# A mixture-of-experts stage redone in two halves of the nodes, with adding scatters in place of a combine

**Trace summary.** One profiled execution on the slowest core, in us unless ns is written; L12 is line 12 of the kernel. 1 busy time (PEld: TensorE's weight loads), 2 busy tenths in 40 slices (PEclk: granted clock), 3 DMA queues, 4 the chain that ended last, 5 costly groups with the idle time before them and its releaser, 6 DMA issues. The chain is left out here.

```text
span 6042.0 us, 102768 instructions
## 1 busy us (share of the span) xinstructions
PE 4875.7 (81%) x24229; PEld 3274.9 (54%) x24230; DVE 3814.0 (63%) x6903; ACT 2626.7 (43%) x6588; POOL 3246.1 (54%) x3698
## 2 busy tenths in 40 slices
PE   0889999979999999999996677777777777249970
PEld 0434455558888888888885444322222226226640
DVE  8987566658888888888885666455555544412224
ACT  1677877756666666666663333100000001012220
POOL 1677777767677777676672000277777770320016
PEclk7999999989999999999998789899999995569995
DMA  6555677767777777777777234267777772243337
GB/s 260 217 204 226 247 275 278 276 218 253 254 253 254 252 253 254 254 252 253 253 248 252 87 133 150 94 209 209 209 209 209 209 189 62 95 167 115 115 114 230
DMA packets 402789, 1252.40 MB, mean 207 GB/s; under 512 B 64748, under 2 KB 78272, under 8 KB 401856
## 3 DMA queue, kind: packets, MB, share of 16 engines
q0 software_dynamic: 219200, 721.66, 36.7%
q1 hardware_dynamic: 120192, 296.02, 13.5%
q10 hardware_dynamic: 63360, 234.32, 12.0%
HBM read 843.99 MB, written 407.76 MB: 207 GB/s over the span
## 5 line engine op out<-in xcount | busy, mean ns | idle before, releaser
L1472 POOL DMA_INDIRECT p_got<-table_b,p_index x880 | 836.5, 951 | 926.1 <-ACT p_index L1462 652.4
L824 POOL DMA_INDIRECT p_got<-table_a,p_words x880 | 911.7, 1036 | 588.3 <-DMA p_words<-rows 281.5
L1500 PE MATMUL p_ps_a<-p_got,p_hot 128*128 128x512 f32 x1760 | 833.1, 618 | 305.0 <-DMA p_got<-table_b,p_index 219.8
L361 POOL DMA_INDIRECT rows<-p_stage,p_index x784 | 808.4, 1031 | 410.7 <-issue 341.2
L852 PEld LDWEIGHTS p_ps_a<-p_hot,p_m 128*128 128x128 f32 x5280 | 728.9, 192 | 232.9 <-issue 0.6
L887 ACT ACTIVATE p_hot<-p_hot,p_words 128x128 f32<-128x128 f32 x2640 | 820.1, 389 | 14.4
L385 PE MATMUL p_ps_w<-p_wf,p_h 128*128 128x512 f32 x1568 | 819.1, 603 | 0.0
L937 DVE SCALAR_TENSOR_TENSOR p_sums<-p_sums,edge_keep,p_ps_a 128x1024 f32 x441 | 564.7, 1280 | 348.0 <-PE p_ps_a L855 346.6
L1500 PEld LDWEIGHTS p_ps_a<-p_got,p_hot 128*128 128x128 f32 x1760 | 325.4, 194 | 812.4 <-issue 740.1
L855 PE MATMUL p_ps_a<-p_hot,p_m 128*128 128x128 f32 x5280 | 734.5, 276 | 0.0
L852 PE MATMUL p_ps_a<-p_hot,p_m 128*128 128x128 f32 x5280 | 732.3, 275 | 0.0
(11 more groups left out here) (297 smaller groups left out, 7225.5 us busy)
## 6 DMA issues: line engine op xcount, KB each, us to landing
p_words<-rows ACTq DMA_DIRECT2D x440, 520.0 KB, 4.0
rows<-p_zeros SPq DMA_DIRECT2D x98, 520.0 KB, 2.7
packed<-p_zeros SPq DMA_DIRECT2D x53, 512.0 KB, 7.7
p5b_rows<-packed SPq DMA_DIRECT2D x106, 256.0 KB, 2.6
results<-p5b_y SPq DMA_DIRECT2D x106, 256.0 KB, 2.0
agg<-p_sums SPq DMA_DIRECT2D x49, 512.0 KB
p_agg<-agg SPq DMA_DIRECT2D x49, 512.0 KB, 4.8
p_got<-table_a,p_words POOLq DMA_INDIRECT x880
```

What stands on the lines that cost most here:

```text
L361: nc.gpsimd.indirect_dma_start(out=io["rows"], out_offset=bass.IndirectOffsetOnAxis(ap=index[:, k, c:c + 1], axis=0), in_=stage[:, k, c, : ...
L824: nc.gpsimd.indirect_dma_start(out=got[:, u, c, :], out_offset=None, in_=io["table_a"], in_offset=bass.IndirectOffsetOnAxis(ap=words[:, u, ...
L1472: nc.gpsimd.indirect_dma_start(out=got[:, k, c, :], out_offset=None, in_=io["table_b"], in_offset=bass.IndirectOffsetOnAxis(ap=index[:, k, ...
L1500: nc.tensor.matmul(ps_a[:, g, :], hot[:, u % 2, c, :], got[:, u, c, :], start=(c % 2 == 0), stop=(c % 2 == 1)).then_inc(spent, 1)
```

**Old kernel.**

| | us |
|---|---|
| time before, median of 3 (lowest to highest) | 6045.26 (6043.62 to 6047.65) |
| the profiled execution: its own time | 6043.78 |
| its span in the profile | 6042.0 |
| first instruction of `route` (VectorE memset) | at 5015.86 |
| first and last scatter to `packed` | at 5216.20 and 5339.02 |
| first expert tile on TensorE | at 5354.45 |
| first index copy of `combine` | at 5864.49 |
| last vector instruction of `combine` | at 6033.61 |

**Task.**

```python
def _L1_ffn_ref(x, router_w, router_b, W1, b1, W2, b2):
    ...
    logits = xf @ router_w + router_b
    probs = jax.nn.softmax(logits, axis=-1)
    sel_w, sel_idx = jax.lax.top_k(probs, TOP_K)              # TOP_K = 2, 8 experts
    sel_w = sel_w / (jnp.sum(sel_w, axis=-1, keepdims=True) + 1e-09)
    comb = jnp.zeros((n, N_EXPERTS), dtype=xf.dtype)
    comb = comb.at[jnp.arange(n)[:, None], sel_idx].add(sel_w)
    h = jnp.einsum('nd,edf->nef', xf, W1) + b1[None]
    h = jax.nn.gelu(h, approximate=False)
    y = jnp.einsum('nef,efd->ned', h, W2) + b2[None]
    return jnp.einsum('ne,ned->nd', comb, y)
...
x = x + _L0_gnn_ref(_layernorm(x, axis=-1), ...)
x = x + _L0_ffn_ref(_layernorm(x, axis=-1)[None], ...)[0]
x = x + _L1_gnn_ref(_layernorm(x, axis=-1), ...)
x = x + _L1_ffn_ref(_layernorm(x, axis=-1)[None], ...)[0]
```

**Patch.** The nodes are split in two halves (tiles 0 to 24 and 25 to 48), and each expert has a region of its own for each half in a new array `moe`, so that a place is known as soon as the batch is counted. The router ranks, counts and scatters batch by batch, from a ring of three buffers. A row in `moe` carries its eight weights and its node's number. Tiles start at the region's first row; the last tile of a region is shifted back over rows that a former tile has, and those rows get weight 0. Rows before a region's start are fillers with distinct nodes and weight 0. The output gets `acc` first; `expert_tiles` then takes 112 tiles, the two halves in turn, copies the tile's first-layer weights on VectorE, makes the hidden layer already turned, weights the result on ScalarE, and GpSimd adds it to the output rows by an indirect DMA with `compute_op=add`. An adding DMA waits for the one before it of the same half. `combine`, `packed` and its zeros are gone.

```diff
...
+MOEW = D + N_EXP + 2
+HALF_T = (NB + 1) // 2
+CAP = HALF_T * P + P
+HALF_R = N_EXP * CAP + 2 * P
+NH, NH1 = ((2 * t * P + N_EXP * (P - 1)) // P for t in (HALF_T, NB - HALF_T))
+MT = NH + NH1
+assert MT % 8 == 0 and NH == NH1 + 2
...
-                for n in range((i - 1) * CLEAR, min(i * CLEAR, NT // 2)) if i else ():
-                    sp.dma_start(io["packed"][n * 2 * P:(n + 1) * 2 * P, :].rearrange("(p j) w -> p (j w)", j=2),
-                                 zeros[:]).then_inc(cleared, 16)
...
-            sp.wait_ge(cleared, 16 * (NT // 2))
...
+        RB = 3
...
+            for i in range(NBATCH):
+                sp.dma_start(io["out"][i * TB * P:(i + 1) * TB * P, :].rearrange("(t p) d -> p t d", p=P),
+                             acc[:, i * TB:(i + 1) * TB, :]).then_inc(x3_out, 16)
+            sp.wait_ge(empty_ok, 1)
+            for h in range(2):
...
+            def scatter(i, s):
+                pool.wait_ge(rows_ok, i + 1)
+                pool.sem_inc(passed, 1)
                 for j in range(TB):
-                    scatter(j, i * TB + j + 1)
-            for j in range(TB):
-                pool.wait_ge(scattered[j], 32 * NBATCH)
+                    for k in range(2):
+                        nc.gpsimd.indirect_dma_start(
+                            out=io["moe"], out_offset=bass.IndirectOffsetOnAxis(ap=at[:, s, k, j:j + 1], axis=0),
+                            in_=rows[:, s, j, :], in_offset=None).then_inc(scattered[s], 16)
+            for i in range(NBATCH):
+                scatter(i, i % RB)
+            for k in range(RB):
+                pool.wait_ge(scattered[k], 16 * 2 * TB * len(range(k, NBATCH, RB)))
...
+            def counts(i):
+                pe.wait_ge(picked_ok, i + 1)
+                flat = picked_h[:].rearrange("p t e -> p (t e)")
+                nc.tensor.matmul(ps_c[:, 0, 0:TB * E], tri_h[:], flat, start=True, stop=False, skip_group_check=True)
+                for h, a, b in parts(i):
+                    for j in range(a, b - 1):
+                        n = b - 1 - j
+                        nc.tensor.matmul(ps_c[:, 0, (j + 1) * E:b * E].rearrange("p (t e) -> p t e", e=E), ones_h[:],
+                                         picked_h[:, j:j + 1, :].to_broadcast([P, n, E]), start=False,
+                                         stop=b == TB and j == b - 2, skip_group_check=True)
+                for h, a, b in parts(i):
+                    for j in range(a, b):
+                        mm = nc.tensor.matmul(ps_c[:, 1, h * E:(h + 1) * E], ones_h[:], picked_h[:, j, :], start=j == a,
+                                              stop=j == b - 1, skip_group_check=True)
+                mm.then_inc(summed, 1)
...
+            for i in range(NBATCH):
+                t, s = i * TB, i % RB
                 for j in range(TB):
                     b = j % 2
                     pe.wait_ge(xn_ok, t + j + 1)
                     pe.wait_ge(xT_ok, ONE + t + max(j - 1, 0))
                     for k in range(4):
-                        mm = nc.tensor.transpose(ps_t[:, b, k * P:(k + 1) * P], xn[:, j, k * P:(k + 1) * P], ident)
+                        mm = nc.tensor.transpose(ps_t[:, b, k * P:(k + 1) * P], rows[:, s, j, k * P:(k + 1) * P], ident)
                     mm.then_inc(turned, 1)
                     if j == 0:
                         pe.wait_ge(kept, ONE + i)
                     if j:
                         logits(pe, nc, xT_ok, ONE + t + j, ps_l, xT, rw, j - 1, logits_ok)
                 logits(pe, nc, xT_ok, ONE + t + TB, ps_l, xT, rw, TB - 1, logits_ok)
...
+                if i:
+                    counts(i - 1)
+                for h in range(2):
+                    if i == FIRST_OF[h] + 1:
+                        rank_others(h)
+                    if i == FIRST_OF[h] + 2:
+                        name_fillers(h)
+            counts(NBATCH - 1)
...
         @block.scalar
         def _(act):
-            with act.Fori(0, NBATCH) as i:
-                norms.root(act, i + 1)
+            def shares(i):
+                act.wait_ge(shifted, i + 1)
+                nc.scalar.activation(prob[:], prob[:], ACT.Exp).then_inc(exp_ok, 1)
+            for i in range(NBATCH):
+                act.wait_ge(var_ok, i + 1)
+                nc.scalar.activation(small[:, 4, :], small[:, 0, :], ACT.Sqrt).then_inc(std_ok, 1)
+                if i:
+                    shares(i - 1)
                 for j in range(TB):
                     act.wait_ge(turned, ONE + i * TB + j + 1)
                     act.wait_ge(logits_ok, ONE + i * TB + max(j - 1, 0))
                     nc.scalar.copy(xT[:, j % 2], ps_t[:, j % 2, :].rearrange("p (k n) -> p k n", k=4)).then_inc(xT_ok, 1)
-            act.wait_ge(shifted, 1)
-            nc.scalar.activation(prob[:], prob[:], ACT.Exp).then_inc(exp_ok, 1)
+            shares(NBATCH - 1)
...
+            def measure(i):
                 for j in range(TB):
...
+                    nc.vector.bn_stats(stats[:, j, :], row_of(i * TB + j)).then_inc(stats_ok, 1)
+                dve.wait_ge(stats_ok, (i + 1) * TB)
                 for j in range(TB):
...
+                    last = nc.vector.bn_aggr(mv[:, j, :], stats[:, j, :])
+                link(last)
+                nc.vector.tensor_scalar(small[:, 0, :], mv[:, :, 1], EPS, None, ALU.add).then_inc(var_ok, 1)
+            def normalise(i):
+                s = i % RB
+                v, r, t, scale, std = (small[:, k, :] for k in range(5))
+                dve.wait_ge(var_ok, i + 1)
+                dve.wait_ge(std_ok, i + 1)
+                link(nc.vector.reciprocal(r, std))
+                link(nc.vector.tensor_tensor(t, r, r, ALU.mult))
+                link(nc.vector.tensor_tensor(t, t, v, ALU.mult))
+                link(nc.vector.tensor_scalar(t, t, -0.5, 1.5, ALU.mult, ALU.add))
+                link(nc.vector.tensor_tensor(scale, r, t, ALU.mult))
+                if i >= RB:
+                    dve.wait_ge(scattered[s], 16 * 2 * TB * (i // RB))
+                for j in range(TB):
+                    nc.vector.tensor_scalar(rows[:, s, j, 0:D], row_of(i * TB + j), mv[:, j, 0:1], scale[:, j:j + 1],
+                                            ALU.subtract, ALU.mult).then_inc(xn_ok, 1)
...
+            def shift(i):
+                dve.wait_ge(logits_ok, ONE + (i + 1) * TB)
+                nc.vector.tensor_tensor(prob[:], ps_l[:, 0:TB * E].rearrange("p (j e) -> p j e", j=TB),
+                                        rb[:].to_broadcast(over), ALU.add).then_inc(kept, 1)
+                dve.wait_ge(kept, ONE + i + 1)
+                link(nc.vector.tensor_reduce(red[:, 0, :], prob[:], AX.X, ALU.max))
+                nc.vector.tensor_tensor(prob[:], prob[:], each(0), ALU.subtract).then_inc(shifted, 1)
+            def choose(i):
...
+                dve.wait_ge(exp_ok, i + 1)
+                link(nc.vector.tensor_reduce(red[:, 1, :], prob[:], AX.X, ALU.add))
+                link(nc.vector.reciprocal(red[:, 2, :], red[:, 1, :]))
+                link(nc.vector.tensor_tensor(prob[:], prob[:], each(2), ALU.mult))
+                nc.vector.tensor_tensor(cmp24, other, mine_p, ALU.is_gt)
+                link(nc.vector.tensor_tensor(cmp4, other, mine_p, ALU.is_equal))
+                link(nc.vector.tensor_tensor(cmp[:], cmp[:], lower[:].to_broadcast([P, TB, E * E]), ALU.mult))
+                link(nc.vector.tensor_tensor(cmp[:], cmp[:], cmp2[:], ALU.add))
+                link(nc.vector.tensor_reduce(rank[:], cmp4, AX.X, ALU.add))
+                nc.vector.tensor_scalar(picked_h[:], rank[:], 2.0, None, ALU.is_lt).then_inc(picked_ok, 1)
+                for h in range(2):
...
+            turns = [0, 0]
+            def send(i):
+                s = i % RB
+                for k in range(2):
+                    last = nc.vector.tensor_scalar(chosen[:, k], rank[:], float(k), None, ALU.is_equal)
+                link(last)
...
+                dve.wait_ge(summed, i + 1)
+                for h, a, b in parts(i):
+                    now, then = turns[h] % 2, (turns[h] + 1) % 2
+                    turns[h] += 1
+                    last = nc.vector.tensor_tensor(place[:, a:b], ps_c[:, 0, a * E:b * E].rearrange("p (t e) -> p t e", e=E),
+                                                   base[:, h, now:now + 1, :].to_broadcast([P, b - a, E]), ALU.add)
+                    nc.vector.tensor_tensor(base[:, h, then, :], base[:, h, now, :], ps_c[:, 1, h * E:(h + 1) * E], ALU.add)
+                link(last)
+                for k in range(2):
+                    last = nc.vector.tensor_tensor(valued[:, k], chosen[:, k], place[:], ALU.mult)
+                link(last)
+                link(nc.vector.tensor_reduce(place_f[:], valued[:], AX.X, ALU.add))
+                nc.vector.tensor_copy(at[:, s], place_f[:]).then_inc(rows_ok, 1)
...
+            measure(0)
+            normalise(0)
+            for i in range(NBATCH):
+                if i < NBATCH - 1:
```

(203 more changed lines are left out.)

406 lines of the change are left out of this document (164 added, 242 removed).

**Effect.** New time over old: 0.952, so faster.

| | us |
|---|---|
| before, median of 4 (lowest to highest) | 6046.45 (6043.62 to 6052.44) |
| after, median of 4 (lowest to highest) | 5755.52 (5754.5 to 5759.34) |
| ratio after to before, with its 95% interval | 0.952 (0.9509 to 0.9531) |
| span of the profiled execution, before and after | 6042.0 and 5753.0 |

The account below looks back on a forecast made before the run. The change was taken to act on the last 1026 us: router, expert tiles and combine. Savings of 65 + 17 + 168 + 5 us, less about 20, gave about 235 us: 5810 us predicted, range 5735 to 5930.

Parts of the forecast that it names:

- The combine: Stage after the tiles, 178 us from first index copy to end: goes, less about 10 us for the last adding scatter.
- The router: Router up to the first tile: scatters run under longer batches of about 32 us; about 275 us in all, 65 us saved.
- The strongest way to the other side: Expert tiles: adding scatters taking 14 us to land make a tile 7 us, the time about 6105 us; slower given 0.07.
- The tiles: Expert tiles: 112 at 4.35 us, 490 us in all, without the turn of hidden rows; 15 to 20 us saved.
- The worry of the prediction, twice as many weight loads: Expert tiles: each loads twice as many weights, set against losing the hidden rows' turn, within the estimated 4.35 us a tile.
- The copy of the weights on VectorE: Expert tiles: VectorE's new weight copy, about 1 us, fits in the estimated tile time.
- The zeros: Node layers: zeroing `packed` leaves them, at most 10 us saved, entered as 5 us in the sum.
- The charge of 20 us for starting long straight-line code: Taken off the summed saving of 255 us: about 20 us lost to starting long straight-line code.

**Why the prediction was right, and which of its terms were mis-sized.**

**The main cause.** The kernel lost 291 us (6046.5 to 5755.5) because moving the experts' results to the output went from a stage of its own to the background of the expert tiles. The old combine took 177.5 us; left are 11.7 us from the last add's issue to the end. With the adding scatters left out altogether the kernel took 5741.8 us, only 13.8 us less than with them, and its tiles ran at the same pace, TensorE busy 100 of 100 us. The second cause is the router, whose scatters now run under its batches: 338.6 us became 273.1. The lengths of these two stretches are read from the traces; no run put the old combine or the old router back alone.

**The combine: 168 us forecast, 166 found.** The prediction gave the stage's 178 us less about 10 us for a last scatter. That step was right.

**The router: 65 us forecast, 65.5 found, partly by luck.** The prediction said that batches would get longer, since VectorE waits for counts that TensorE makes behind the next batch's logits, and only then measures the batch after. That is what the trace has: 28.9 us a batch where no tables or fillers fall in it, 31.4 us on average, against 21.3 before. With the statistics alone moved ahead of that wait a batch took 23.3 us and the kernel 5725.0 us, 30.5 us less. So the mechanism was right. That the sum hit is luck: it was 275 us and came out at 273.1 because two errors cancelled. A batch was priced at 32 us (9 to the first normalised rows, 4 to the first copy, 19 of logits and counting) and had 8.2, 3.8 and 16.9, so seven of them came to 202 us and not 224. The tables and fillers between the first batch and the last took the 15 us given for all of them. For the rest, the longer first batch, what follows the last batch's logits, the last scatters and the change of stage, the sum left 36 us, and it took 56. (338.6 less 275 is 64, not 65; that changes nothing.) The scatters of a batch are 18 us of GpSimd and fit in it; GpSimd waits for VectorE's places and not the other way. TensorE's granted clock stayed at 0.50, 1.2 GHz, in the router before and after, and was 1.00, 2.4 GHz, in the tiles of both.

**The strongest way to the other side: it did not happen, but it was the right place to look.** The nodes are split in two halves whose tiles alternate, and the prediction's danger was the rule that one adding scatter of a half has to land before the next of that half may go: at 14 us from release to landing the stage would have taken 785 us. The trace has 1.58 us of issue and a median landing of 4.8 us, against a slot of 7.9 us (two tiles of 3.94 us). With both halves in one chain the adds were 5.9 us apart, TensorE fell to 74 us busy in 100, and the kernel took 5969.2 us in one run, 213.7 us more. So without the alternation about three quarters of the gain would be gone, and with it each add has some 2 us to spare. The Trainium skill, page "DMA: Bandwidth & Descriptors", section "Rules for kernel authors", says that an accumulating DMA reads its destination and writes it later, that a write which lands in between is lost, and that one must therefore wait for the earlier DMA's semaphore. The 213.7 us are what this wait costs when each add makes it for the one just before it, and not for the one of its own half; no run here shows a lost sum.

**The tiles: 17 us forecast, 45 found.** This is the term that was mis-sized most. The prediction took 4.35 us a tile, 490 us for 112 tiles. A tile takes 3.94 us, 441 us for 112, and 24 us more pass until the stage is at its pace; that start costs the same before (510.0 us less 106 tiles of 4.59), and the 490 us had no term for it. The step that failed is the price of leaving out the turn of the hidden rows: the prediction took little more than its matmuls, and left out what hung on it. Before, the second layer waited for ScalarE's copy of the turned rows: from the start of the next rows' turn to the second layer were 0.79 us, now 0.44. The turn itself was 0.22 us. Making the hidden layer already turned removes both, 0.57 of the 0.65 us that a tile lost, and TensorE is busy 100 of 100 us where it was busy 96. This is read from the traces, as no run put the turn back; the cause of the last 0.1 us is open. The worry of the prediction, twice as many weight loads, cost little: 16 loads and matmuls of 128 columns run in 1.79 us (5501.17 to 5502.96 in the trace), where eight of 256 columns took 1.81 (5605.91 to 5607.72). An explanation by the register that TensorE loads for each tile's expert, twice before and once now, found no support: with the second load put back, its value unused, the pace stayed at 3.94 us and the kernel took 5760.4 us, 4.8 us more. Before, the first layer also took its weights' address from that register, and that use was not put back. The copy of the weights on VectorE takes 0.69 us and fits, as forecast.

**The zeros: 5 us forecast, at most 10; 13 to 15 found.** The stores of 27 MB of zeros were in the way of the node layers' own stores: with them put back the kernel took 5771.0 us, 15.5 us more, and ScalarE waited 24.0 us for the stores of its rows. The same wait, 23.0 us, stands in the trace of the kernel before, and the prediction did not price it. The router begins 12.6 us earlier in the trace of the kernel after.

**The charge of 20 us for starting long straight-line code was wrong.** No run shows this term. From the router's first instruction to its first logits the trace has 34.5 us, against 31.5 before; from the last scatter's issue to the first tile 15.3 us, against 15.4; and the 24 us until the tiles are at their pace are the same in both.

**The sum.** Forecast 65 + 17 + 168 + 5 - 20 = 235 us; found 65.5 + 45.2 + 165.8 + 12.6 = 289.0 us. The 54 us between them are 28 of the tiles, 20 of the charge and 8 of the zeros, less 2 of the combine. All three large errors made the forecast too cautious: 235 us and 3.9% against 291 us and 4.8%. The measured time lies in the range of 5735 to 5930 us, toward its lower end.

**What to carry to other kernels.**

A scatter that adds can take the place of a stage that gathers and sums, if the stage before it has spare time on GpSimd and on the DMA engines; what must be checked is release to landing against the work between two adds that may touch the same rows, and splitting those rows into two sets that alternate doubles the allowed time. When a step is removed from a pipelined loop, price also the wait behind it, from the start of one matmul group to the start of the next, not only its own matmuls. When a batch loop is made to feed others early, look for work that does not depend on the awaited result and put it ahead of the wait.

**What the runs showed of the hardware that was not expected.**

Adding shows up in three places for the same 256 KB: 1.58 us instead of 0.96 on GpSimd, 4.8 us instead of 2.7 to landing, and 0.74 instead of 0.49 of DMA busy share, while the profile counts 133 and 137 GB/s, nearly the same traffic, for both. The scatters' own packets take 53.1 instead of 16.9% of the DMA engines' time for 26 MB. An adding scatter lands no sooner when it is alone in flight: 5.1 us in one chain, 4.8 us with two chains. For float32, 16 weight loads of 128x128 with 128 moving columns each took as long as 8 such loads with 256 moving columns each (1.79 and 1.81 us a first layer at the full clock).
